# Which tiles of a three-layer graph network go to TensorE as plain float32, chosen by layer

**Profile.** One profiled execution on the slowest core, in us unless ns is written; L12 is line 12 of the kernel. 1 busy time (PEld: TensorE's weight loads), 2 busy tenths in 40 slices (PEclk: granted clock), 3 DMA queues, 4 the chain that ended last, 5 costly groups with the idle time before them and its releaser, 6 DMA issues.

```text
span 2414.7 us, 33420 instructions
## 1 busy us (share of the span) xinstructions
PE 2233.8 (93%) x8422; PEld 1480.5 (61%) x8422; DVE 1844.5 (76%) x2755; ACT 1595.1 (66%) x2415; POOL 595.4 (25%) x231
## 2 busy tenths in 40 slices
PE   5799999998999999999999989999899999999997
PEld 1466665665566655666557666576665766566664
DVE  3577789777797677976889767887688877798754
ACT  0277775776758677686766767667675777755474
POOL 2101271013700046000640016301261013600164
PEclk8899999999999999999999999999999999999999
DMA  9624374543754348443573437644375443750001
GB/s 198 125 76 157 96 181 123 159 135 94 170 138 148 127 111 174 118 159 110 140 175 112 158 106 158 155 126 150 99 167 132 151 149 95 167 122 1 18 29 41
DMA packets 382390, 304.70 MB, mean 126 GB/s; under 512 B 25681, under 2 KB 349393, under 8 KB 382161
## 3 DMA queue, kind: packets, MB, share of 16 engines
q1 hardware_dynamic: 364880, 294.29, 45.7%
q10 hardware_dynamic: 17280, 7.87, 1.4%
HBM read 276.89 MB, written 25.17 MB: 125 GB/s over the span
## 4 chain that ended last, share of the span: by engine, by line
PE 62%; DVE 9%; DMA 9%; issue 8%; ACT 7%; SPq 3%; ACTq 1%; DVEq 1%; POOL 0%; POOLq 0%
PE ps_z L967 16%; DMA deg_rows<-in_adj_dram 9%; PE ps_z L855 8%; PE ps_z L862 6%; PE ps_z L864 6%; PE ps_z L866 6%; PE ps_e L951 4%; PE ps_e L953 4%; PE ps_e L955 4%; PE ps_e L877 3%; SPq L364 3%; DVE a_lo L661 3%; ACT a_hi L467 2%; ACT deg_rows L423 2%; DVE prob L798 1%
## 5 line engine op out<-in xcount | busy, mean ns | idle before, releaser
L661 DVE TENSOR_TENSOR a_lo<-adj_t,a_hi 128x1024 fp32r<-128x1024 f32 x576 | 696.4, 1231 | 171.7 <-ACT a_hi L467 170.6
L467 ACT ACTIVATE a_hi<-adj_t 128x1024 fp32r<-128x1024 f32 x512 | 533.4, 1052 | 257.8 <-PE ps_z L866 248.2
L1001 POOL TENSOR_TENSOR prob<-prob,adj_t 128x2048 f32<-128x2048 f32 (+1 forms) x128 | 478.9, 3742 | 275.7 <-ACT prob L577 275.7
L862 PE MATMUL ps_z<-a_hi,xs_lo 128*128 128x512 f32 x1152 | 427.1, 452 | 81.0 <-DVE a_lo L661 72.0
L967 PE MATMUL ps_z<-prob,h_norm 128*128 128x512 f32 x1024 | 459.9, 593 | 11.3 <-DVE prob L798 8.8
L864 PE MATMUL ps_z<-a_hi,xs_hi 128*128 128x512 f32 x1152 | 360.2, 394 | 0.0
L866 PE MATMUL ps_z<-a_lo,xs_hi 128*128 128x512 f32 x1152 | 358.1, 392 | 0.0
L855 PE MATMUL ps_z<-adj_t,xs_full 128*128 128x512 f32 x768 | 354.0, 592 | 0.0
L862 PEld LDWEIGHTS ps_z<-a_hi,xs_lo 128*128 128x128 f32 x1152 | 204.1, 190 | 207.1 <-DVE a_lo L661 98.0
L990 POOL TENSOR_TENSOR feat<-feat,bias 128x512 f32<-128x512 f32 x32 | 52.1, 1628 | 1110.8 <-DVE xs_lo L646 1110.8
L967 PEld LDWEIGHTS ps_z<-prob,h_norm 128*128 128x128 f32 x1024 | 193.4, 190 | 215.1 <-issue 206.1
(11 more groups left out here) (85 smaller groups left out, 2204.5 us busy)
## 6 DMA issues: line engine op xcount, KB each, us to landing
deg_rows<-in_adj_dram SPq DMA_DIRECT2D x224, 512.0 KB, 4.2
stage<-in_adj_dram SPq DMA_DIRECT2D x896, 128.0 KB, 3.0
first<-in_adj_dram SPq DMA_DIRECT2D x64, 256.0 KB, 7.5
feat<-in_x_dram SPq DMA_DIRECT2D x64, 128.0 KB, 3.1
x_dram<-feat SPq DMA_DIRECT2D x32, 256.0 KB, 2.4
h_dram<-h_rows SPq DMA_DIRECT2D x40, 192.0 KB, 2.1
h_in<-h_dram ACTq DMA_DIRECT2D x120, 64.0 KB, 3.0
x_back<-x_dram SPq DMA_DIRECT2D x40, 192.0 KB, 2.9
```

The costliest lines, as they stand in the source:

```text
L467: nc.scalar.activation(a_hi[BUFFER[u]][:], half_columns(t, h), ACT.Copy).then_inc(s_hi_act, 1)
L661: nc.vector.tensor_tensor(a_lo[BUFFER[u]][:], half_columns(t, h), a_hi[BUFFER[u]][:].bitcast(F32), ALU.subtract).then_inc(s_lo, 1)
L862: nc.tensor.matmul(ps_z[g], xs_lo[:, t], chunk_of_unit(hi, g), start=t == 0, stop=False)
L1001: nc.gpsimd.tensor_tensor(r, r, adj_t[:, t, cols], ALU.mult).then_inc(s_prob, 1)
```

**Old kernel.**

| what | before |
|---|---|
| median of three runs | 2411.59 us |
| the profiled execution | 2416.52 us, span 2414.7 us |
| mean granted TensorE clock | 0.983 |
| PE busy | 2233.8 us (93%) |
| DVE busy | 1844.5 us (76%) |
| ACT busy | 1595.1 us (66%) |
| 430 to 450 us (the start of layer two of the second graph): DVE, ACT, PE busy | 18.23, 13.96, 18.73 of 20 us |
| 450 to 485 us (the rest of that layer): DVE, ACT, PE busy | 21.67, 28.29, 33.37 of 35 us |
| a_lo (L661), all of them | 576, mean 1231 ns |
| a_hi on ACT (L467), all of them | 512, mean 1052 ns |
| idle of ACT before `deg_rows` sums (L423), ended by the DMA | 93.0 us, 86 times |

**Task.**

```python
# for each of 8 graphs: x is 2048x128, adj is 2048x2048, all float32
def _gcn(x, adj_norm, W, b, act):
    z = jnp.einsum('bij,bjf->bif', adj_norm, x)      # the gather: 2048x2048 by 2048x128
    z = jnp.einsum('bif,fo->bio', z, W) + b
    return act(z) if act is not None else z
adj_norm = _normalize_adj(adj)                       # dinv * adj * dinv, dinv = (row sum + EPS)^-0.5
h = _gcn(x, adj_norm, W1, b1, jax.nn.relu) + x
h = _gcn(h, adj_norm, W2, b2, jax.nn.relu) + h
h = _gcn(h, adj_norm, W3, b3, None) + h
# then, on h: one graph attention layer over the same adj (scores, masked softmax,
# product with adj, gather, gate)
```

**Modification.** Which tiles are plain now depends on the layer. The first layer keeps tiles 2, 6, 10 and 14; in the second and third, tiles 2 and 10 become split, and 6 and 14 stay plain. The counts that semaphores wait for follow. The places in the order where VectorE does epilogues, `xs_lo` and its own `a_hi`, and where ScalarE sums rows, stay as they are.

```diff
-NATIVE = (2, 6, 10, 14)
-SPLIT_TILES = [t for t in range(T) if t not in NATIVE]
-SPLIT_UNIT = [t not in NATIVE for _, t, _ in UNITS]
+NATIVE = ((2, 6, 10, 14), (6, 14), (6, 14))
+SPLIT_TILES = [(layer, t) for layer in range(L) for t in range(T) if t not in NATIVE[layer]]
+SPLIT_UNIT = [t not in NATIVE[layer] for layer, t, _ in UNITS]
...
-    return layer * len(SPLIT_TILES) + sum(1 for s in SPLIT_TILES if s <= t)
+    return sum(1 for s in SPLIT_TILES if s <= (layer, t))
...
-            xs = xs_full if t in NATIVE else xs_hi
+            xs = xs_full if t in NATIVE[layer] else xs_hi
...
-            if t in NATIVE:
+            if t in NATIVE[layer]:
                 return
...
-            if h == 0 and t in NATIVE:
+            if h == 0 and t in NATIVE[layer]:
...
-            if t in NATIVE:
+            if t in NATIVE[layer]:
```

More of the change, by code:

```diff
@@ L840, in gather_unit @@
             layer, t, h = UNITS[u]
-            if h == 0 and t in NATIVE:
+            if h == 0 and t in NATIVE[layer]:
                 pe.wait_ge(s_xhi, L * T * b + layer * T + t + 1)
             elif h == 0:
-                pe.wait_ge(s_xlo, L * len(SPLIT_TILES) * b + split_tiles(layer, t))
+                pe.wait_ge(s_xlo, len(SPLIT_TILES) * b + split_tiles(layer, t))
             if t == 0 and layer > 0:
@@ L987, in pool_layers @@
                     pool.wait_ge(s_xhi, L * T * b + (L - 1) * T + (g + 1) * TG)
-                    pool.wait_ge(s_xlo, L * len(SPLIT_TILES) * b + split_tiles(L - 1, (g + 1) * TG - 1))
+                    pool.wait_ge(s_xlo, len(SPLIT_TILES) * b + split_tiles(L - 1, (g + 1) * TG - 1))
                     h = feat[:, g * TG:(g + 1) * TG]
```

**After the run.** Change in run time: +0.71%.

| | before | after |
|---|---|---|
| median of five runs each, taken together | 2408.39 us (2403.23 to 2412.35) | 2426.80 us (2421.95 to 2433.47) |
| ratio, 95% interval | | 1.0071 [1.0053, 1.0089] |
| the profiled execution | 2416.52 us | 2433.47 us |
| mean granted TensorE clock | 0.983 | 0.984 |

The account below looks back on a forecast made before the run. The prediction took TensorE to bound most of the three layers. It summed the losses as 14 x 0.8 + 2 x 1 = 13 us and forecast 2424 us, range 2403 to 2446.

Parts of the forecast that it names:

- The sum of 13.2 us: Layers two and three of all graphs: 14 x 0.8 + 2 x 1, given as 13 us lost.
- VectorE is the engine in the way at tile 2, and TensorE waits about 1.1 us for its second `a_lo` there.: Start of the layer: VectorE has no gap, the second `a_lo` falls behind the last epilogue, TensorE waits about 1.1 us.
- Tile 6 then starts 1.6 us later in both layers.: After tile 2: VectorE's lead is not rebuilt and its own `a_hi` (0.6 us) shows, so tile 6 starts 1.6 us later.
- Tile 10 gives back 0.65 us a layer where no rows are summed.: Tile 10, last graph: VectorE has slack there, so splitting it gives 0.65 us back.
- About 1 us lost in each of the last graph's two layers.: Last graph, layers two and three: late tile 6 less tile 10's gain, about 1 us lost in each.
- In the 14 layers with row sums 0.8 us is lost in each: Other 14 layers: tile 10's gain mostly lost, late start partly hidden, ScalarE nearly full; 0.8 us lost in each.
- The reason given, that the DMA sets the pace of the sums: Layers with row sums: sums come every 3 us and wait about 1 us each for their DMA, which sets their pace.
- TensorE's 22 us of saved work as the way to the other side.: All 16 layers: idle VectorE and ScalarE time absorbs the added work, giving 2392 us; faster by over 0.5% had chance 0.13.

**Why the forecast of a small loss was right, and where its steps missed.**

**Main cause.** The change splits tiles 2 and 10 in the second and third layers. What costs is tile 2. With tile 2 alone split the kernel took 2427.7 us against 2407.2 us before (ratio 1.0110, interval 1.0055 to 1.0164), with tile 10 alone 2408.0 us (1.0004). Tile 2's two units stand where VectorE has no gap: behind the last layer's epilogues and ahead of a stretch where it owes an `a_lo` at every unit and an `xs_lo` at most of them (before, it was busy for 21.3 of the 22.4 us around that place in the last graph). As a plain tile it kept TensorE busy for 3.6 us while VectorE got ahead; split, it hands VectorE two more `a_lo` of 1.2 us there. TensorE then waits 0.84 us for one of them, and as VectorE has no lead up to tile 6, what else VectorE is late with there shows too: 0.20 us in layer two of the last graph, 1.28 us in layer three.

**What was forecast.** 2424 us from 2411.6 us, a loss of 13 us; measured 2426.8 us from 2408.4 us, a loss of 18.4 us. (The sum of 13.2 us gives 2424.8 us, not 2424.) The way and the size of the loss were right, and tile 2 as its place; that the sum came so near is in part luck, as the steps show:

- *VectorE is the engine in the way at tile 2, and TensorE waits about 1.1 us for its second a_lo there.* It held; the wait was 0.84 us in the trace. That VectorE holds TensorE up there was also shown by taking two `a_hi` of 0.7 us from it: the stretch got 0.6 to 0.7 us shorter in the last graph.
- *Tile 6 then starts 1.6 us later in both layers.* Missed in both, in opposite ways: 1.02 us in layer two and 2.08 us in layer three of the last graph. In layer two the terms were about right, and the sum was not: a wait of 1.1 us and 0.6 us for VectorE's own `a_hi`, less the 0.7 us that TensorE saves on tile 2's two units, come to 1.0 us, and the 0.7 us were not taken off. (Without VectorE's two `a_hi` units 6 to 11 of layer two took 8.29 us instead of 8.75.) In layer three I left out GpSimd: its bias addition lies on the same stretch and makes one `xs_lo` take 1.40 us instead of 0.35. With that addition held back, units 6 to 11 of layer three fell from 9.8 to 8.7 us. The two errors nearly cancel, 3.1 us for both layers against 3.2 forecast, and that is luck.
- *Tile 10 gives back 0.65 us a layer where no rows are summed.* Undersized: 0.81 us in each layer of the last graph with tile 10 alone split.
- *About 1 us lost in each of the last graph's two layers.* The sum came out near (1.5 us against 2), the split did not: 0.20 and 1.27 us.
- *In the 14 layers with row sums 0.8 us is lost in each, since tile 10's gain is mostly lost and part of the late start is hidden.* The gain is lost: tile 10 alone saved nothing in the whole kernel, though the last graph's layers put it at 13 us for eight graphs. The late start is hidden in part only in layer three, where units 4 to 11 took 1.85 us more and units 14 to 17 gave 0.79 us back; in layer two nothing came back behind it. Layer two lost 1.62 us on average, layer three 1.18 us, 1.4 us in place of 0.8. This is the mis-sized term, 14 x 0.6 = 8 us in the profiled pair, more than the whole miss of 5 us in the medians; some 3 of these 8 us are two more falls of TensorE's clock. The reason given, that the DMA sets the pace of the sums, was read from two sums: 86 of all 224 waited for it. With the row sums cut to an eighth the change still cost 12.5 us (2359.9 to 2372.3 us), so 12 of the 18 us are VectorE's and GpSimd's. Some 6 us come only with the full sums; that these are tile 10's lost saving fits the run with tile 10 alone, but is not shown.
- *TensorE's 22 us of saved work as the way to the other side.* It never came near: TensorE's busy time fell by 8 us and its waits for `a_lo` rose from 72.0 to 97.6 us. Such a wait costs TensorE more than the length that the trace gives it: from start to start, the two units around the wait of 0.84 us took 3.87 us and the two around the one of 0.20 us 3.17 us, against 2.72 us for two split units in a run, so 0.3 and 0.25 us more.

**Place or amount.** As many split units put at tiles 6 and 10 cost 0.27% (2415.6 against 2409.3 us), at tiles 10 and 14 0.67% (2426.7 against 2408.7 us). In the last graph, which sums no rows, both were faster than before in the second and third layer together, by 1.35 and by 2.0 us. So an added `a_lo` costs where it meets VectorE's work across the layer boundary: behind it, at tile 2, with and without the sums; ahead of it, at tile 14, as a net loss only with them. Where ScalarE also sums rows, more split units cost something wherever they lay. How ScalarE, VectorE and the DMA of the sums share that last part was not taken apart.

**The clock.** The mean granted clock was 0.983 before and 0.984 after, so it doesn't explain the loss as a whole. The equal means hide that its falls moved: at the start of layer three there were three before and five after, and in the attention the clock fell in six of seven phases before and in five after. With tiles 10 and 14 split it is a part of the loss: in the seven graphs with row sums TensorE waited 3.9 to 4.0 us at the start of layer three instead of 2.4 to 2.6, the clock fell in all seven, and the mean clock of ten runs was 0.980 against 0.984.

**What to carry to other kernels.**

An operation that is slow on the bottleneck engine can be a breathing space for the engine that feeds it; before making it faster there, look whether the feeder has idle time at that very place, not on average (VectorE was 76% busy over the span and had almost none at the layer start). When the same saving sits in several places, try them one at a time: here one was worth nothing and the other cost 20 us, and the sum looked like one small loss. A phase without the competing work, such as the last graph without row sums, shows the change's bare price for nothing. And a mean clock that stays the same can hide falls that moved to another place.

**What the hardware showed that I had not expected.**

GpSimd and VectorE held each other up. An addition of GpSimd took 1.28 us beside VectorE's epilogue and 2.15 us when it began while VectorE wrote `a_lo`, and VectorE's next `xs_lo`, 0.35 us otherwise, took 1.40 us and ended only when GpSimd had. The kernel before had the same pair of rows (2.14 and 1.39 us), and TensorE did not wait behind them. The Trainium skill, in "SBUF — State Buffer", section "SBUF: two separate sides", says that the two engines share a pair of ports that is an exclusive lock held for a whole instruction, also between a VectorE operation with two inputs in on-chip memory and a GpSimd operation that reads from it. By that page first one and then the other should block, and the trace agrees, with 2.15 and 1.40 us.

TensorE's clock fell at a layer boundary. In the changed kernel, second graph, TensorE waited 2.42 us for the first `a_lo` of layer three, and the granted clock was 0.50, that is 1.2 GHz, for the 3.4 us from 499.7 us on, and 0.99 after that. The windows of that stretch (length, then busy time and count of PE, PEld, DVE, ACT, POOL; clock; DMA share; GB/s):

```profile
499.70:503.10 3.40, 3.40 (x14) 3.01 (x13) 2.49 (x5) 2.10 (x3) 0.00 (x0) 0.50 0.00 0
503.10:506.50 3.40, 3.40 (x21) 2.92 (x20) 3.37 (x6) 1.41 (x3) 0.00 (x0) 0.99 0.48 154
```

It cost 1.6 us there: units 0 to 3 of that layer took 9.02 us, against 7.39 us in the seventh graph, where the clock stayed at 1.00. In the kernel before, the same graph's wait of 2.41 us was followed by no fall, and the third graph's of 2.44 us by one. Over all runs traced with full sums, waits of 2.4 to 2.6 us at this place were followed by a fall in some graphs and not in others; waits of 3.9 to 4.0 us, with tiles 10 and 14 split, by a fall each time; waits of 1.26 us, with the sums cut, never.
